# Side projections of the next layer in bursts of 4 and 3 over four score banks

**Trace summary.** How to read it: one execution, slowest core, us unless ns; L and a number is a source line. 1 busy time by engine, 2 the same in 40 slices (tenths; PEclk the granted TensorE clock), 3 DMA queues, 4 the chain that set the end, 5 groups by cost and what they waited for, 6 DMA issues and landing times. The chain is left out here.

```text
span 1951.2 us, 39271 instructions
## 1 busy us (share of the span) xinstructions
PE 1835.1 (94%) x15517; PEld 963.0 (49%) x15517; DVE 1344.5 (69%) x2353; ACT 1133.3 (58%) x1657; POOL 969.9 (50%) x1021
## 2 busy tenths in 40 slices
PE   7989999989999999999999999999999888899998
PEld 3476888855665333333333333333333456577644
DVE  1353777775667999999999999999800355567622
ACT  2170666645623777767677777777777445666411
POOL 1010455559711887878788787878878310000000
PEclk9999999988999999999999999999999999999999
DMA  6002443466674111111110110110011140466000
GB/s 223 0 2 50 119 126 114 124 167 169 182 187 133 25 21 25 25 21 17 25 25 13 25 25 15 23 25 1 2 43 34 52 129 19 142 191 165 14 0 10
DMA packets 105397, 132.23 MB, mean 68 GB/s; under 512 B 9047, under 2 KB 94875, under 8 KB 104860
## 3 DMA queue, kind: packets, MB, share of 16 engines
q1 hardware_dynamic: 104364, 128.39, 25.1%
q10 hardware_dynamic: 864, 1.51, 0.3%
HBM read 89.78 MB, written 38.55 MB: 66 GB/s over the span
## 5 line engine op out<-in xcount | busy, mean ns | idle before, releaser
L1140 DVE TENSOR_REDUCE c_top<-c_ps 128x1 f32<-128x500 f32 x1344 | 828.6, 672 | 84.5 <-PE c_ps L886 43.4
L805 POOL TENSOR_SCALAR c_values<-c_values 125x896 f16<-125x896 f32 x768 | 721.5, 939 | 253.9 <-ACT c_values L1356 220.5
L1356 ACT ACTIVATE c_values<-c_ps 125x896 f32<-125x896 f32 x768 | 661.0, 916 | 240.2 <-PE c_ps L963 239.9
L975 PE MATMUL c_ps<-c_values,c_total 125*32 125x448 f32 x3072 | 370.3, 553 | 1.5 <-POOL c_values L805 1.5
L886 PE MATMUL c_ps<-kx,c_qx 64*128 64x500 f16 x1152 | 313.4, 382 | 16.7 <-DVE c_top L1140 9.1
L963 PE MATMUL c_ps<-c_qx,kx 64*125 64x448 f16 x1536 | 252.0, 361 | 5.7 <-ACT c_values L1356 5.0
L886 PEld LDWEIGHTS c_ps<-kx,c_qx 64*128 64x128 f16 x1152 | 82.3, 93 | 280.9 <-DVE c_top L1140 221.4
L826 PE MATMUL c_ps<-shared_w,c_rows 128*125 128x256 f32 x768 | 181.5, 379 | 0.0
L826 PEld LDWEIGHTS c_ps<-shared_w,c_rows 128*125 128x125 f32 x768 | 143.9, 187 | 23.6
L980 PE MATMUL c_ps<-c_values 125*16 125x448 f16 x1536 | 144.0, 353 | 0.0
L1824 ACT ACTIVATE c_probs<-c_clipped,c_attend 125x896 f32<-125x896 f32 x96 | 108.3, 1136 | 55.6 <-DVE c_clipped L1856 55.6
(11 more groups left out here) (281 smaller groups left out, 2184.8 us busy)
## 6 DMA issues: line engine op xcount, KB each, us to landing
c_rows<-in_ctx_T SPq DMA_DIRECT2D x96, 250.0 KB, 3.1
kx<-k_parts SPq DMA_DIRECT2D x192, 93.8 KB, 3.6
v<-c_halves SPq DMA_DIRECT2D x48, 265.6 KB
c_v<-v SPq DMA_DIRECT2D x16, 796.9 KB
k_parts<-c_parts SPq DMA_DIRECT2D x48, 250.0 KB, 2.5
k_T<-c_kback SPq DMA_DIRECT2D x48, 250.0 KB, 5.0
c_kT<-k_T SPq DMA_DIRECT2D x16, 750.0 KB
f_wgu<-in_f_Wgu SPq DMA_DIRECT2D x2, 1408.0 KB, 18.8
```

What stands on the lines that cost most here:

```text
L805: nc.gpsimd.tensor_scalar(probs[:, n % SLOTS], expo[:, n % SLOTS], ROUND_AT, 1.0, ALU.add, ALU.mult).then_inc(s["rounded"], 1)
L975: nc.tensor.matmul(ps[32 * g:32 * g + 32, 3, 0:TOKENS], total[:], expo[:, n % SLOTS, g % 2, :], start=(at == 0), stop=False, skip_group_ch ...
L1140: nc.vector.tensor_reduce(top[:, pair % 2, tile, at:at + 1], ring(n)[:, 0:BLOCK], AX.X, ALU.max)\
L1356: nc.scalar.activation(expo[:, n % SLOTS], ps[0:KP, 4 + 2 * (n % 2):6 + 2 * (n % 2), 0:TOKENS], ACT.Exp, scale=UNSCALE, bias=LN255).then_i ...
```

**Timings so far.**

| what | value |
|---|---|
| median of 3 runs | 1957.03 us (1953.2 to 1959.94) |
| span of the profiled execution | 1951.2 us |
| PE busy | 1835.1 us (94%) |
| DVE busy | 1344.5 us (69%) |
| ACT busy | 1133.3 us (58%) |
| POOL busy | 969.9 us (50%) |
| score matmuls of the first pass, L886 | x1152, mean 382 ns |
| key halves, L944 | x384 matmul records, 103.6 us |
| value halves, L948 | x384 matmul records, 103.7 us |
| value halves copied out, L1207 | x96, mean 422 ns |
| VectorE maxima, L1140 | x1344, mean 672 ns |

**Task.**

```python
# layer 0: queries, keys, values and probabilities rounded to 8-bit steps
q, k, v = _fq_sym(q * scale, axis=-1), _fq_sym(k, axis=-1), _fq_sym(v, axis=2)
attn = jnp.einsum('bhqd,bhkd->bhqk', q, k)
attn = jax.nn.softmax(attn.astype(jnp.float32), axis=-1)
attn = _fq_unsigned(attn, axis=-1)
out = jnp.einsum('bhqk,bhkd->bhqd', attn, v)
# layer 1: keys and values of the same context (the "side" projections)
k = proj(at, Wk, bk, T)
v = proj(at, Wv, bv, T)
```

**Patch.** In the first 26 blocks the steps follow `FIRST_ORDER`: the two pairs of scores, a burst of four side halves, the three single scores, a burst of three. Before, the halves came two at a time at four places. In that pass the ring of score banks has four banks, not three, and goes back to three before the second pass uses bank 3. `ring_banks` works out which bank each step has and which step had it before. Value halves are stored one at a time, through five half slots, not two slots of two halves.

```diff
--- before.py
+++ after.py
@@ -443,10 +443,13 @@
 
 
 TIMES = (PAIRS + 1) * BLOCKS + LAG
-SIDE_FROM, SIDE_EARLY, SIDE_LATE, SIDE_EACH, SIDE_HALVES = 2, 42, 6, 2, 7
+SIDE_FROM, SIDE_EARLY, SIDE_LATE, SIDE_HALVES = 2, 42, 6, 7
 EARLY_PARTS = 4 * SIDE_EARLY
-K_SLOTS, V_SLOTS, ROW_SLOTS = 3, 2, 3
-SIDE_PLACES = ("pair", 0), ("one", 0), ("score", 3), ("one", 1)
+K_SLOTS, V_SLOTS, ROW_SLOTS = 3, 5, 3
+FIRST_PASS = BLOCKS + LAG
+SIDE_PLACES = {("pair", 2): 4, ("one", 1): 3}
+LATE_SIDE_PLACE = "pair", 0
+FIRST_ORDER = (("pair", 0), ("pair", 2), ("one", 0), ("mixed", 0), ("one", 1))
 ORDER = (("score", 0), ("score", 1), ("pair", 0), ("product", 0), ("one", 0), ("pair", 2), ("score", 2), ("score", 3),
          ("mixed", 0), ("product", 1), ("one", 1))
 
@@ -476,14 +479,17 @@
 
     scoring, again = T < PAIRS * BLOCKS, 0 <= second(T) < PAIRS * BLOCKS
     sides = side_halves(T)
-    for what, i in ORDER:
+    for what, i in FIRST_ORDER if T < FIRST_PASS else ORDER:
         if what in ("pair", "one", "mixed") and scoring or what in ("score", "product") and again:
             yield what, i
         if (what, i) == ("pair", 0) and T % BLOCKS == 1 and 0 < T // BLOCKS <= PAIRS:
             yield "maxima", T // BLOCKS - 1
-        for _ in range(SIDE_EACH):
-            if (what, i) in SIDE_PLACES and sides:
-                yield "side", sides.pop(0)
+        if T < FIRST_PASS:
+            for _ in range(SIDE_PLACES.get((what, i), 0)):
+                if sides:
+                    yield "side", sides.pop(0)
+        elif (what, i) == LATE_SIDE_PLACE and sides:
+            yield "side", sides.pop(0)
     if folded_pair(T) is not None:
         yield "fold", folded_pair(T)
 
@@ -501,6 +507,17 @@
                 n += 1
     at["fold", PAIRS - 1] = n
     return at
+
+
+def ring_banks(place):
+
+    wide = min(n for what, n in place.items() if what[0] in ("pair", "one", "mixed") and what[1] >= FIRST_PASS)
+    banks, before, last = [], [], {}
+    for n in range(place["fold", PAIRS - 1] + 1):
+        banks.append(n % 4 if n < wide else n % 3)
+        before.append(last.get(banks[n]))
+        last[banks[n]] = n
+    return banks, before
 
 
 def layer0_cross_attention(nc, k, d):
@@ -570,13 +587,13 @@
         side_bk = sb("c0_sidebk", [128, C2])
         side_bv = k.shared_rows
         side_k = k_back_all[:, 0:K_SLOTS * C2 * UNIT].rearrange("p (s c n) -> p s c n", s=K_SLOTS, c=C2)
-        side_v = halves_all[0:KP, 0:V_SLOTS * 2 * H * (HD + 1)]\
-            .rearrange("p (s t h e) -> p s t h e", s=V_SLOTS, t=2, e=HD + 1)
+        side_v = halves_all[0:KP, 0:V_SLOTS * H * (HD + 1)]\
+            .rearrange("p (s h e) -> p s h e", s=V_SLOTS, e=HD + 1)
         ps = ctx.enter_context(nc.psum_tensor("c0_ps", [128, 8, 512], F32))
         cs = k.sems("b0", "ones ones_row l0 l1 l2 kv k_max v_unit v_seen v_read k_scale k_inv k_int k_float k_back hi lo kT "
                    "placed stored vlink vzero v_reduced v_scale v_inv v_times v_int v_steps "
                    "q_load q q_link q_halves q_turned q_out q_stored")
-        s = k.sems("c0", "side_w side_l0 side_l1 side_l2 k_given k_taken k_st0 k_st1 k_st2 v_given v_taken v_st0 v_st1 side_ones qx qx_zero q_mixed kx_ones w const "
+        s = k.sems("c0", "side_w side_l0 side_l1 side_l2 k_given k_taken k_st0 k_st1 k_st2 v_given v_taken v_st0 v_st1 v_st2 v_st3 v_st4 side_ones qx qx_zero q_mixed kx_ones w const "
                    "given taken rows link scored2 exp rounded vlink pv pv_sb tail ctx ctxT ctxT_sb y "
                    + NORM_SEMS)
         loaded = [cs["l0"], cs["l1"], cs["l2"]]
@@ -586,11 +603,13 @@
         q_ps = ps[0:TP, 6:8, :].rearrange("p b (t n) -> p (b t) n", n=D)
         q_turned = ps[:, 6:8, :].bitcast(F16)[:, :, 0:C2 * TOKENS].rearrange("p i (c n) -> p i c n", c=C2)
         side_loaded = s["side_l0"], s["side_l1"], s["side_l2"]
-        k_stored, v_stored = (s["k_st0"], s["k_st1"], s["k_st2"]), (s["v_st0"], s["v_st1"])
+        k_stored = s["k_st0"], s["k_st1"], s["k_st2"]
+        v_stored = s["v_st0"], s["v_st1"], s["v_st2"], s["v_st3"], s["v_st4"]
         y = ps[0:TP, 2:4, :].rearrange("p b (t n) -> p (b t) n", n=D)
         pv = ps[:, 3, 0:TOKENS]
         place = ring_places()
-        ring = lambda n: ps[:, n % 3, :]
+        ring_bank, ring_before = ring_banks(place)
+        ring = lambda n: ps[:, ring_bank[n], :]
         wide = HD + 1
 
         def rounds(engine, step, flush=lambda r: None, after={}):
@@ -716,22 +735,23 @@
                 for T in range(TIMES):
                     load_in_first_pass(T)
                     for part in side_halves(T):
-                        if part % 2 == 0:
+                        m, kind, half = part // 4, part // 2 % 2, part % 2
+                        if (kind, half) == (0, 0):
                             continue
-                        m, kind = part // 4, part // 2 % 2
                         if part < EARLY_PARTS:
-                            sp.wait_ge(s["v_taken" if kind else "k_taken"], 2 * m + 2)
+                            sp.wait_ge(s["v_taken" if kind else "k_taken"], 2 * m + half + 1)
                         else:
                             sp.wait_ge(s["taken"], place["side", part] + 1)
                         if kind == 0:
                             sp.dma_start(k.k1_T.rearrange("(c p) n -> p c n", p=128)[:, :, m * UNIT:(m + 1) * UNIT],
                                          side_k[:, m % K_SLOTS]).then_inc(k_stored[m % K_SLOTS], 16)
                         else:
-                            if m + ROW_SLOTS < UNITS:
+                            if half == 1 and m + ROW_SLOTS < UNITS:
                                 load_unit(m + ROW_SLOTS)
-                            sp.dma_start(k.v1.rearrange("(t p) n -> p t n", p=KP)[:, 2 * m:2 * m + 2, :],
-                                         side_v[:, m % V_SLOTS].rearrange("p t h e -> p t (h e)"))\
-                                .then_inc(v_stored[m % V_SLOTS], 16)
+                            j = 2 * m + half
+                            sp.dma_start(k.v1.rearrange("(t p) n -> p t n", p=KP)[:, j, :],
+                                         side_v[:, j % V_SLOTS].rearrange("p h e -> p (h e)"))\
+                                .then_inc(v_stored[j % V_SLOTS], 16)
                     if T == 2 * BLOCKS:
                         load_projection()
                     if 0 <= second(T) < PAIRS * BLOCKS:
@@ -742,7 +762,7 @@
                 for a in range(K_SLOTS):
                     sp.wait_ge(k_stored[a], UNITS // K_SLOTS * 16)
                 for a in range(V_SLOTS):
-                    sp.wait_ge(v_stored[a], UNITS // V_SLOTS * 16)
+                    sp.wait_ge(v_stored[a], len(range(a, 2 * UNITS, V_SLOTS)) * 16)
 
             @block.gpsimd
             def _(pool):
@@ -871,8 +891,8 @@
 
 
                 def ring_free(n):
-                    if n >= 3:
-                        pe.wait_ge(s["taken"], n - 2)
+                    if ring_before[n] is not None:
+                        pe.wait_ge(s["taken"], ring_before[n] + 1)
 
                 def keys_loaded(T):
                     pair, at = divmod(T, BLOCKS)
@@ -889,6 +909,8 @@
 
                 def both_heads(T, t):
                     n = place["pair", T, t]
+                    if ring_before[n] is not None and (ring_before[n + 1] or 0) < ring_before[n]:
+                        ring_free(n)
                     ring_free(n + 1)
                     first(T, t, 0, n)
                     first(T, t, 1, n + 1)
@@ -1202,10 +1224,11 @@
                         last = nc.vector.tensor_scalar(side_k[:, m % K_SLOTS, half, :], bank[:, 0:UNIT],
                                                        side_bk[:, half:half + 1], None, ALU.add)
                     else:
-                        if m >= V_SLOTS and half == 0:
-                            dve.wait_ge(v_stored[m % V_SLOTS], (m // V_SLOTS) * 16)
+                        j = 2 * m + half
+                        if j >= V_SLOTS:
+                            dve.wait_ge(v_stored[j % V_SLOTS], (j // V_SLOTS) * 16)
                         last = nc.vector.tensor_tensor(
-                            side_v[:, m % V_SLOTS, half, :, 0:HD],
+                            side_v[:, j % V_SLOTS, :, 0:HD],
                             bank[0:KP, 0:D].rearrange("p (h e) -> p h e", e=HD),
                             side_bv[:].rearrange("p (h e) -> p h e", e=HD), ALU.add)
                     last.then_inc(done, 1)
```

**Effect.** The kernel needs nearly the same time, 0.37% less.

The changed kernel takes 1950.42 us (median of 20 runs, 1939.88 to 1954.21) against 1956.03 us before (20 runs in the same sessions, 1946.81 to 1965.18). The ratio is 0.9963 with a 95% interval of 0.9949 to 0.9977: 0.37% faster, about 7 us.

What follows compares the result with a forecast made beforehand. TensorE was taken to bound the first pass of the first head pair. Less switching (7 to 9 us) and half stores (1 to 2) made 9 us off 1957.0: 1948 us, 8 in 10 between 1940 and 1956.

Steps and rivals of the forecast that it cites:

- TensorE is the bound there, VectorE is not: First pass of first head pair: TensorE bounds a period of 8.24 us without waiting; VectorE's work makes 6.2 us.
- Fewer switches save 0.3 to 0.4 us a block: First pass, first head pair: four 0.12 us borders go, one returns; 7 to 9 us saved over 24 periods.
- Half stores spare 1 to 2 us: Five half slots for two full ones may spare 1 to 2 us of some 11 us lost to stops.
- The stop of TensorE and the fall of the clock near 474 us: Between 474 and 491 us TensorE stopped for row loads and value banks, granted clock 0.60; half slots may spare some.
- The way to a slower time: 48 more store issues and bunched demands make loads late twice more, about 8 us each: about 1964 us; slower 0.08.

**Why the prediction was right.**

The forecast was 1948 us, from 1940 to 1956, and faster by over 0.3% as the likeliest case. Measured were 1950.4 us and 0.37% (0.23 to 0.51%). The main cause of the gain: in the first pass of the first head pair TensorE, which has no idle time in an undisturbed block, switches less often between score matmuls on 64 rows and matmuls on 128. A block of it fell from 8.24 to 7.85 us.

1. **TensorE is the bound there, VectorE is not.** Right. VectorE's reductions and copies make 6.2 us a block, and it followed even 7.44 us a block, which a better order of the scores gave. The reserve needed the fourth score bank: with the ring at three banks and all else as changed, TensorE waited 0.77 us in each block for a reduction, a block took 8.80 us and the kernel 1966.8 us, slower than before. The bank alone, in the old order, left the block at 8.24 us.

2. **Fewer switches save 0.3 to 0.4 us a block.** Right in size: 0.39 us, or 9.4 us over the 24 blocks with side work (the trace has 8.6 of it in the 22 inner ones). The way to it was too simple, and the close number is partly luck. The forecast counted a border wherever a score and a side half meet, at 0.12 us each: four fewer and one new, 0.36 us. What costs in the runs is an excursion from 128 rows to 64 and back, about 0.31 us: about 0.09 on the way in (a side half ahead of 64-row scores takes 0.94 us, ahead of a mixed score 0.85) and 0.22 on the way out (a pair occupies 0.32 us, not 0.21, and the half behind it takes 0.11 more). A mixed score on all 128 rows between side halves costs nothing beyond its 0.20 us. So two changes of the row count went, not three net borders, and a third got cheaper, because it ends at the mixed score and not at a side half. The forecast had too many borders at too low a price, and the two errors offset each other. Five orders fit:

| order of a block | excursions to 64 rows | us a block |
|---|---|---|
| four bursts, before | 4 | 8.24 |
| five bursts, one around the mixed score | 4 | 8.24 |
| three bursts | 3 | 7.94 |
| two bursts, the mixed score between the singles (the change) | 3, one of them ending at the mixed score | 7.85 |
| two bursts, mixed score first, singles side by side | 2, and one score time less | 7.44 |

From 8.24 one excursion less gives 7.93, the same with one way out 0.11 cheaper 7.82, and two less with one score of 0.21 us less 7.41. The five-burst order was forecast from this account before it ran, at 8.2 to 8.3 us; the three-burst order and the last one from a flat price of about 0.1 us a change, at 7.95 to 8.1 and 7.4 to 7.55. The 64-row scores also read another tensor of queries than the mixed score, and no run has that apart from the rows: what the runs show is that these borders cost and the others don't. The Trainium skill, "TensorEngine Tiling (Array Packing)", section Key Properties, says that "Changing tiling mode (not just tile) drains the TensorE". The runs agree that such a change costs time; whether it goes into emptying the array or into the weight loads, no run here shows.

3. **Half stores spare 1 to 2 us.** In the changed kernel this fits, as far as it can be told: with the order and the bank changed but whole stores, the kernel was 0.27% faster than before (0.08 to 0.46%), with the half stores 0.37%. The difference of about 2 us is inside the noise, and in the traces the stops of blocks 2 to 23 differ by 1.8 us (11.6 and 9.8). Alone, on the kernel before, the half stores were worth more: 0.24% (0.08 to 0.40%), about 5 us. So the parts don't add: about 5 us for the order with the bank, about 5 for the half stores, 7 for all. With intervals this wide a plain sum is not ruled out either.

4. **The stop of TensorE and the fall of the clock near 474 us.** The forecast put it down to late row loads and busy value banks, and hoped that more slots would shrink it. The two blocks behind it took 13.96 and 12.35 us before and 13.54 and 10.25 after. The first of them stayed long with the half stores alone (13.32 us) and with the fourth bank alone (14.76), so it doesn't hang on the slots. The second fell to 8.24 us with the half stores alone; single traces can't tell whether through them. What starts the stop stands in both kernels: at block 8 SyncE issues two large transfers of rows of ones, which stand with the keys and carry the queries' maxima. In the changed kernel the next issues take 2.97 and 3.71 us rather than 0.4 (before: 3.45 and 3.68), so context rows arrive late, TensorE idles 4.6 us, and the granted clock of the next 17 us falls to 0.83 on average. With these transfers in six parts, tried on the changed kernel only, the stop was gone, the clock stayed at 1.00 and the kernel took 1939.3 us.

5. **The way to a slower time**, that more issues and bunched demands make loads late twice more, at a price of 8 us each, did not come. Stops above undisturbed blocks went from 12.6 to 9.8 us. But it was near: with the mixed score first and the singles side by side blocks took 7.44 us, and 16.3 us of stops stood in that trace.

Why 11.1 us less in the first pass became 7 us in the timed medians is partly open. In the pair of profiles compared, 1.2 us went to the time before the first mixed score and 5.0 to the untouched code behind the last score, 430.7 us after 425.7; in other profiles that last stretch lay between 424.9 and 434.1 us with no order by kernel. A pair of profiles can't tell the mean of the stops either.

**What to carry to other kernels.**

Where TensorE is the bound, look for changes between 64-row and 128-row matmuls, each way some 0.1 to 0.2 us here, and sort its stream by how many array rows a matmul uses: put 64-row matmuls for the two row halves next to each other, keep full-row ones beside full-row ones, and give the reader enough PSUM banks for the longer burst, or the order costs more than it gives. Then look for stops that both versions share: here cutting one bulk load of the busy stretch into six spread parts was worth 8 to 11 us, as much as the change itself, since behind the large transfers the small, urgent ones of the same issuer came late. With the mixed score first, the singles side by side and the second head pair's keys and rows of ones loaded late, the kernel took 1932.2 us. For effects of a few us in 2000 compare the period of an inner block in the traces, which repeats to 0.02 us, and not spans, which here differ by up to 9 us in code that nobody changed.

**What the runs showed of the hardware that was not expected.**

- A switch between 64-row and 128-row matmuls is not symmetric: about 0.09 us on entering 64 rows, 0.22 us on leaving for a float32 half, and 0.11 us where a float16 mixed score comes next (0.32 us for a single ahead of it, with 0.21 for its 500 columns). Where the extra 0.11 us on the way to a float32 half comes from was not tried.
- A change from float32 to float16 between matmuls that both use 128 rows cost nothing that the trace shows: 0.20 us for the mixed score.
- Behind two transfers of 375 KB each (16 rows of 24 blocks of 1000 bytes), whose issues were short in themselves (1.33 us for both), the next two issues lasted 2.97 and 3.71 us; behind the first of six pieces they took 0.34 and 0.40. DMA traffic from 458 to 475 and from 475 to 492 us rose from 155 and 189 GB/s to 202 and 210.
